# One load per image and a newly placed image stretch in an attention-plus-experts kernel

## The chip, the cores and the metric

The kernel runs on one core of a Trainium2 chip. Its engines work side by side, each through its own list of instructions in order: PE (TensorE, matrix products), DVE (VectorE), ACT (ScalarE), POOL (GpSimd) and SP (SyncE, which only issues DMA). They wait for each other through semaphores. The metric is the device time of one execution in microseconds (us); the median of several runs counts.

## What is computed

16 images of 128 channels x 1024 tokens pass through a channel attention and then a mixture of experts, each with a residual:

```python
x = x + conv_ref(ln_c(x), gamma, beta, W_qkv, temperature, W_out, b_out, 8)   # per image: layer norm, q, k, v,
                                                                             # l2 norms, softmax(q k^T * 8), @ v, @ W_out
t = to_tokens(x)                                                             # 16 * 1024 tokens of 128 channels
t = t + ffn_ref(ln_t(t), Wg, bg, W1, b1, W2, b2)                             # 8 experts, 128 -> 512 -> 128
x = from_tokens(t, x)

# ffn_ref
top_w, top_i = top_k(xf @ Wg + bg, 2); top_w = softmax(top_w)
for e in range(8):
    out = out + w_dense[:, e:e+1] * (gelu(xf @ W1[e] + b1[e]) @ W2[e] + b2[e])
```

## The kernel before, in words

There are three stretches.

**Image stretch** (`phase1`). Each image goes through about forty pieces: PE turns it so that tokens stand on partitions (`x_turn`), DVE takes the moments (`ln1`), ACT makes the seed of the inverse root (`rstd1`), DVE refines it (`nb1`), ACT normalises (`xhat`). PE forms the Gram matrix of the channels (`gram`), turns the normalised image back (`t_turn`), multiplies the Gram matrix with the q and k weights (`gw`). From that come the scores, the norms of q and k (`ss`, `rnorm`, `qk`), the softmax and one 128x128 matrix for the image. `y` applies it, `x2` on DVE adds the residual, `x2_turn` on PE turns the sum and computes the gate's logits. Then follow a second layer norm (`ln2`, `rstd2`, `nb2`, `lg`), the two best experts (`top`), the ranks within each expert, and `rows`, which writes into `slot` where each token's two copies go. POOL sends the copies to the DRAM array `rows` by 16 indirect DMAs per image (`send_0` to `send_3`). SP stores the sum to the DRAM array `x2d`.

The order of the pieces on each engine comes from a table of numbers: `PLACE` gives a place within a schedule that repeats every `PERIOD` = 41.0, which holds two images. `phase1` sorts the pieces of each engine by place. The places are not times: only their order counts, and each piece still waits for its semaphores. Three turns are written out, five run in a loop, two are written out again. Extras are put among the pieces: the constants, and for each of the eight experts a split of its weights into a high part (ACT, L687 and L688) and a low part (DVE, L991 and L993), at 0.4 and 0.45 of a period and then every 0.3 periods. ACT issues the loads of further weights between them.

Every image is loaded twice by SP: into `x_cm`, two buffers, for the first turn, and into `x_res`, two buffers, for the residual. The sum overwrites `x_res`.

**Expert stretch** (`phase2`). A table in SBUF says how many pairs of tiles (2 x 384 tokens) each expert has. The loops run to bounds that each engine reads from it into registers, eight reads (`value_load`). Every engine does the first tile pair's opening work and reads its bounds after it. SP loads the rows, PE multiplies, ACT applies the gelu, DVE scales, POOL scatters the results to `outs`. SP brings the sums back from `x2d` meanwhile.

**Result stretch** (`phase3`). For each image SP loads its two expert results per token (1 MiB) into one of two buffers `z`; DVE adds them (`z_add`), PE turns the sum (`result_turn`), DVE adds the image (`result`), ACT issues the store. It is a loop over pairs of images, each piece for both images of a pair before the next piece.

Of the kernel before, what the change touches and what calls it, by code (L numbers as in the profile page):

```python
# [60 lines left out]
PERIOD = 41.0  # L61
PLACE = dict(
    x_turn=0.0, ln1=13.1, rstd1=15.7, nb1=17.9, xhat=19.3, t_turn=16.7, tcm=24.6, gram=15.6, gram_out=23.6, gw=17.6,
    gwk=27.9, wgw=31.8, scores=29.1, sct=39.4, ss=37.8, rnorm=38.8, qk=44.8, scm=33.0, softmax_in=45.4, exps=43.3,
    softmax_out=49.5, n=40.0, n_out=47.7, m=44.4, m_out=48.5, y=49.0, x2=56.2, x2_turn=49.8, ln2=65.4, rstd2=61.7,
    nb2=68.7, lg=69.3, xf_a=75.3, xf_b=66.6, top=70.1, gate_exp=74.3, ranks=68.2, rows=75.3, send_0=53.4,
    send_1=58.4, send_2=63.5, send_3=68.5)
BUFFERS = 8
W_IMAGES = 4 * HID // TOKENS
# [14 lines left out]
def build(nc, x, ln_gamma, ln_beta, W_qkv, temperature, W_out, b_out, Wg, bg, W1, b1, W2, b2, out, rows, outs, x2d):  # L84
    ctx = ExitStack()
    with ctx:
# [6 lines left out]
        def sem(name):  # L93
# [27 lines left out]
        x_cm, t_rows, x_res, scratch = ([images[:, 2 * i + par, :] for par in range(2)] for i in range(BUFFERS // 2))  # L121
# [47 lines left out]
        z = sb2("z", [P, SUBS, TOP, C])  # L169
        image = lambda n: images[:, bass.ds(n, 1), :].rearrange("p n t -> p (n t)")  # L170
# [34 lines left out]
        x_loaded, xr_loaded, x2_stored, w_staged, xg_loaded, outs_sent, z_loaded = map(  # L205
            sem2, ("x_loaded", "xr_loaded", "x2_stored", "w_staged", "xg_loaded", "outs_sent", "z_loaded"))
# [17 lines left out]

        def phase1(engine, pieces, extra=()):


            split = [(divmod(PLACE[name] + par * PERIOD / 2, PERIOD), par, fn) for name, fn in pieces for par in range(2)]
            order = sorted(((at, int(stage), par, fn) for (stage, at), par, fn in split), key=lambda piece: piece[0])
            stages = int(PLACE["send_3"] / PERIOD + 0.5)  # L230
            pairs = IMAGES // 2

            def turn(r):
                todo = [(at, fn, (r - stage) * 2 + par, par) for at, stage, par, fn in order]
                todo += [(place - r * PERIOD, fn, 0, 0) for place, fn in extra
                         if isinstance(r, int) and r * PERIOD <= place < (r + 1) * PERIOD]
                for _, fn, n, par in sorted(todo, key=lambda piece: piece[0]):
                    if not isinstance(n, int) or 0 <= n < IMAGES:
                        fn(n, par)

            for r in range(stages + 1):
                turn(r)
            with engine.Fori(stages + 1, pairs) as r:
                turn(r)
            for r in range(pairs, pairs + stages):
                turn(r)

        def phase2(engine, turn):

            engine.wait_ge(S["table_ready"], 2)  # L250
            lasts = [engine.value_load(table[0:1, e:e + 1], min_val=LEAST * (e + 1) - 1, max_val=E * (MOST + 1))
                     for e in range(E)]
# [24 lines left out]
        def _(sp):  # L277
            def load_x(n, par):
                sp.dma_start(x_cm[par][:, :], x_v[n]).then_inc(x_loaded[par], 16)

            def load_residual(n, par):
                sp.dma_start(x_res[par][:, :], x_v[n]).then_inc(xr_loaded[par], 16)

            def store_x2(n, par):
                sp.wait_ge(S["x2_turned"], n + 1)
                sp.dma_start(x2d[n], x_res[par][:, :]).then_inc(x2_stored[par], 16)

            load_x(0, 0)
            load_x(1, 1)
# [11 lines left out]
            for par in range(2):  # L301
                load_residual(par, par)
            for e in range(2):
                load_weights(sp, e)
            for par in range(2):
                sp.wait_ge(S["x_turned"], par + 1)
                load_x(2 + par, par)

            def x2_of_turn(r):
                for par in range(2):  # L310
                    store_x2((r - 1) * 2 + par, par)
                for par in range(2):
                    sp.wait_ge(x2_stored[par], r * 16)
                    load_residual(r * 2 + par, par)

            with sp.Fori(1, IMAGES // 2 - 1) as r:
                for par in range(2):
                    sp.wait_ge(S["x_turned"], r * 2 + (par + 1))
                    load_x(r * 2 + (par + 2), par)
                x2_of_turn(r)  # L320
            x2_of_turn(IMAGES // 2 - 1)
            for par in range(2):
                store_x2(IMAGES - 2 + par, par)
# [36 lines left out]
            sp.wait_ge(S["table_ready"], 2)  # L360
# [8 lines left out]
            for par in range(2):  # L369
                sp.wait_ge(x2_stored[par], 16 * IMAGES // 2)  # L370
            all_pairs = phase2(sp, turn)
# [4 lines left out]
            def load_z(n, par):  # L376
                sp.dma_start(z[par][:, :, :, :].rearrange("p s k c -> p (s k c)"), outs_v[n]).then_inc(z_loaded[par], 16)
# [13 lines left out]
        def _(pe):  # L391
# [13 lines left out]
            def x_turn(n, par):  # L405
                pe.wait_ge(x_loaded[par], (n - par) * 8 + 16)
                if not (isinstance(n, int) and n == 0):
                    pe.wait_ge(S["tcm_ready"], n)
                turn_all(pT, lambda s: x_cm[par][:, sub_of(s)], SUBS, S["x_turned"])
# [62 lines left out]
            def x2_turn(n, par):  # L472
# [6 lines left out]
                for s in range(SUBS):  # L479
                    mm = pe.matmul(x2_tm[par][s], x_res[par][:, sub_of(s)], ident_wg[:, :], start=True, stop=True)  # L480
# [69 lines left out]
            def turn_constants(n, par):  # L550

                pe.wait_ge(S["vecs_loaded"], 16 * 3)
                pe.transpose(pM[1][:, 0:P], vecs, ident[:, :])
                pe.wait_ge(S["fold_steps"], FOLD_STEPS)
                for g in range(GROUPS):
                    v0 = 2 * INNER + g * P
                    pe.matmul(pM[1][:, sub_of(1 + g)], wqkv[:, v0:v0 + P], fold[:, :], start=True, stop=True)
                pe.matmul(pM[1][:, 3 * P:3 * P + E], centre[:, :], wg[:, :], start=True, stop=True)
                pe.matmul(pM[0][:, :], fold[:, :], wqkv[:, 0:2 * INNER], start=True, stop=True).then_inc(S["consts_turned"], 1)

            pe.wait_ge(S["pool_consts"], POOL_CONSTS)
            phase1(pe, chain, extra=[(PLACE["x_turn"] + 0.01, turn_constants)])

            pe.wait_ge(S["rows_ready"], IMAGES)
# [5 lines left out]
            phase2(pe, turn)  # L570
# [12 lines left out]
        def _(act):  # L583
# [85 lines left out]
            def constants(n, par):  # L669
                act.wait_ge(S["consts_turned"], 1)  # L670
                act.activation(cols[:, :], pM[1][:, 0:P], ACT.Copy).then_inc(S["consts_out"], 1)
                act.activation(flat(wvT[:, :, :]), pM[1][:, P:(1 + GROUPS) * P], ACT.Copy).then_inc(S["consts_out"], 1)
                act.activation(wqk[:, :], pM[0][:, :], ACT.Copy).then_inc(S["consts_out"], 1)
                act.activation(ident_wg[:, C:SPAN], pM[1][:, 3 * P:3 * P + E], ACT.Copy).then_inc(S["consts_out"], 1)
# [48 lines left out]
            def turn(g, e, next_e, next_g0):  # L723
# [12 lines left out]
                if more:  # L736
# [5 lines left out]
            phase1(act, chain, extra=[(PLACE["xhat"] + 0.01, constants)] + [(PERIOD * (0.4 + e * 0.3), weight_hi(e)) for e in range(E)]  # L742
                   + [(PERIOD * (0.5 + e * 0.3), load_more_weights(e + 2)) for e in range(E - 2)])

            act.preload_act_table_set("gelu_and_others")
            for j in range(2):
                x_hi(0, j)
# [3 lines left out]
            phase2(act, turn)  # L751
# [10 lines left out]
        def _(ve):  # L762
# [102 lines left out]
            def x2_out(n, par):  # L865
                ve.wait_ge(S["y_done"], n + 1)
                ve.wait_ge(xr_loaded[par], (n - par) * 8 + 16)
                ve.scalar_tensor_tensor(x_res[par][:, :], pX2[:, :], BOUT, x_res[par][:, :], ALU.add, ALU.add)\
# [105 lines left out]
            def constants(n, par):  # L974
# [6 lines left out]
                ve.wait_ge(S["copied"], COPIES)  # L981
                ve.wait_ge(S["consts_out"], 4)
# [214 lines left out]
```

## Time and profile before

| | us |
|---|---|
| median of 3 runs (962.48 to 968.98) | 966.73 |
| the profiled execution | 969.48 |
| its span in the trace | 967.7 |
| busy in the span: PE / DVE / ACT / POOL | 739.2 / 661.6 / 537.9 / 554.4 |

The profile is of one execution; its span leaves out some 1.8 us around it. Times in the trace run from the span's start. In a timeline row the first number is the start, the second the length, and brackets at the end give the time that the engine stood idle before the instruction and what ended it; "issue" means that nothing the profile shows was waited for. Register reads and waits are no busy time. A line number is that of the kernel before.

### The profile page before, as it was taken

The page shows a single profiled execution, that of the slowest core. Times are in us where ns is not written, and L with a number is a line of the kernel's source. Part 1 is how long each engine was busy: PE and PEld are TensorE (multiplying, and loading weights), DVE is VectorE, ACT ScalarE, POOL GpSimd, SP SyncE. Part 2 cuts the span into 40 slices and gives each one's busy share as a digit, 9 for nine tenths or more (in the row PEclk, how much of TensorE's full clock was granted, in tenths as well). Part 3 has the DMA queues.
Part 4 walks back from the last instruction along what each step waited for, and adds up shares of the span by engine and source line. Part 5 has one row for each costly group of instructions (what it writes and reads, how often), then busy time and mean ns, then how long its engine had stood idle before and what let it go on. Part 6 is the DMA issues. An engine that isn't in the chain of part 4 may idle for free.

```text
span 967.7 us, 17571 instructions
## 1 busy us (share of the span) xinstructions
PE 739.2 (76%) x4193; PEld 668.7 (69%) x4193; DVE 661.6 (68%) x2132; ACT 537.9 (56%) x1195; POOL 554.4 (57%) x552
## 2 busy tenths in 40 slices
PE   3568778767767650079999999999999999993443
PEld 2456666556545530079999999999999999993332
DVE  2378788978778654057777777777777677773544
ACT  2455455546555422057777777777777677871000
POOL 1006677777777777516666757667766666664000
PEclk9797797979887865589999999999999999997555
DMA  5226244343342323112334243243526222423997
GB/s 181 65 80 199 94 138 146 127 144 126 110 161 75 122 82 135 62 43 83 114 85 155 85 148 87 79 156 86 161 83 193 75 85 80 143 90 132 346 330 262
DMA packets 53320, 124.61 MB, mean 129 GB/s; under 512 B 13081, under 2 KB 29250, under 8 KB 51234
## 3 DMA queue, kind: packets, MB, share of 16 engines
q1 hardware_dynamic: 29858, 77.09, 26.0%
q0 software_dynamic: 17088, 35.55, 10.7%
q10 hardware_dynamic: 6336, 11.54, 3.3%
q8 instruction: 14, 0.23, 0.1%
q14 instruction: 24, 0.20, 0.1%
HBM read 65.35 MB, written 58.79 MB: 128 GB/s over the span
## 4 chain that ended last, share of the span: by engine, by line
PE 50%; POOL 18%; DMA 10%; issue 8%; DVE 8%; ACT 4%; SPq 1%; POOLq 1%; DVEq 0%; ACTq 0%
POOL rows L1131 17%; PE pR L395 7%; DMA z<-outs 7%; PE pM L400 6%; PE pM L401 6%; PE pM L402 6%; PE pT L400 3%; PE pT L402 3%; PE pT L401 3%; PE pX L402 3%; PE pX L400 3%; PE pX L401 3%; DMA xg<-rows 2%; DVE stats L771 1%; PE pM L422 1%
## 5 line engine op out<-in xcount | busy, mean ns | idle before, releaser
L1151 POOL DMA_INDIRECT outs<-y_tm,orow x276 | 304.0, 1101 | 174.9 <-DVE y_tm L1064 112.8
L1131 POOL DMA_INDIRECT rows<-f_tm,slot x256 | 246.6, 963 | 154.6 <-DVE slot L956 78.2
L1036 DVE TENSOR_TENSOR hl<-t_cm,hh 128x768 fp32r<-128x768 f32 x184 | 176.8, 961 | 51.3 <-ACT hh L716 48.1
L400 PE MATMUL pM<-hh,weights 128*128 128x384 f32 x368 | 128.4, 349 | 0.0
L401 PE MATMUL pM<-hl,weights 128*128 128x384 f32 x368 | 124.4, 338 | 0.0
L402 PE MATMUL pM<-hh,weights 128*128 128x384 f32 x368 | 124.1, 337 | 0.0
L706 ACT ACTIVATE t_cm<-pT,cols 128x384 f32<-128x384 f32 x184 | 97.2, 578 | 46.5 <-PE pT L402 41.5
L706 ACT ACTIVATE t_cm<-pX,cols 128x384 f32<-128x384 f32 x184 | 97.0, 573 | 0.0
L716 ACT ACTIVATE hh<-t_cm 128x768 fp32r<-128x768 f32 x92 | 77.9, 847 | 31.1 <-PE pM L402 25.7
L1024 DVE TENSOR_TENSOR xl<-pR,xh 128x384 fp32r<-128x384 f32 x92 | 51.3, 557 | 53.9 <-ACT xh L697 53.3
L395 PE MATMUL pR<-ident,xg 128*128 128x128 f32 x276 | 47.8, 283 | 43.3 <-DMA xg<-rows 39.9
L697 ACT ACTIVATE xh<-pR 128x384 fp32r<-128x384 f32 x92 | 45.2, 491 | 45.8 <-PE pR L395 40.1
L401 PEld LDWEIGHTS pM<-hl,weights 128*128 128x128 f32 x368 | 69.6, 189 | 0.0
L400 PEld LDWEIGHTS pM<-hh,weights 128*128 128x128 f32 x368 | 69.6, 189 | 0.0
L402 PEld LDWEIGHTS pM<-hh,weights 128*128 128x128 f32 x368 | 69.5, 189 | 0.0
L721 ACT ACTIVATE y_cm<-pM,cols 128x384 f32<-128x384 f32 x92 | 53.6, 582 | 28.1 <-PE pM L402 28.1
L400 PE MATMUL pT<-xh,weights 128*128 128x384 f32 x184 | 67.0, 364 | 2.3 <-DVE xl L1024 2.3
L395 PEld LDWEIGHTS pR<-ident,xg 128*128 128x128 f32 x276 | 32.0, 144 | 50.3 <-issue 46.6
L1064 DVE TENSOR_TENSOR y_tm<-pR,wrow 128x384 f32<-128x384 f32 x92 | 51.0, 555 | 18.9 <-PE pR L395 18.9
L402 PE MATMUL pT<-xh,weights 128*128 128x384 f32 x184 | 63.0, 342 | 0.0
L401 PE MATMUL pT<-xl,weights 128*128 128x384 f32 x184 | 62.9, 342 | 0.0
L402 PE MATMUL pX<-xh,weights 128*128 128x384 f32 x184 | 62.2, 338 | 0.0
(185 smaller groups left out, 1605.3 us busy)
## 6 DMA issues: line engine op xcount, KB each, us to landing
xg<-rows SPq DMA_DIRECT2D x92, 198.0 KB
images<-in_x SPq DMA_DIRECT2D x32, 512.0 KB, 4.2
z<-outs SPq DMA_DIRECT2D x16, 1024.0 KB, 7.9
x2d<-images SPq DMA_DIRECT2D x16, 512.0 KB
images<-x2d SPq DMA_DIRECT2D x16, 512.0 KB
out<-images ACTq DMA_DIRECT2D x16, 512.0 KB, 7.8
rows<-z SPq DMA_DIRECT2D x16, 396.0 KB, 3.2
outs<-y_tm,orow POOLq DMA_INDIRECT x276
```

The lines of the kernel that those rows point to most:

```text
L395: mm = pe.transpose(dst[:, sub_of(s)], src(s), ident[:, :])
L400: pe.matmul(dst, ah, bh, start=start, stop=False)
L401: pe.matmul(dst, ah, bl, start=False, stop=False)
L402: return pe.matmul(dst, al, bh, start=False, stop=stop)
L706: act.activation(h[half][:, tile_of(k)], pU[half * HALF + k], ACT.Gelu, bias=B1(e, half * HALF + k)).then_inc(S["gelu_done"], 1)
L716: act.activation(hh[half][:, :], h[half][:, 0:HALF * TILE], ACT.Copy).then_inc(S["hi_by_act"], 1)
L721: act.activation(y_cm[j][:, :], pD[j], ACT.Identity, bias=B2(e)).then_inc(S["y_out"], 1)
L1024: ve.tensor_tensor(xl[j][:, :], pX, xh[j][:, :].bitcast(F32), ALU.subtract).then_inc(S["xl_ready"], 1)
L1036: ve.tensor_tensor(hl[half][:, :], h[half][:, 0:HALF * TILE], hh[half][:, :].bitcast(F32), ALU.subtract)\
L1064: ve.tensor_tensor(y_tm[j][:, :, :], pY.rearrange("p (s c) -> p s c", c=C), over_last(wrow[:, of], C), ALU.mult)\
L1131: po.indirect_dma_start(rows[:, :], bass.IndirectOffsetOnAxis(ap=slot[par][:, k, s:s + 1], axis=0), f_tm[par][:, s, :], None).then_inc(row ...
L1151: po.indirect_dma_start(outs[:, :], bass.IndirectOffsetOnAxis(ap=orow[j][:, s:s + 1], axis=0), y_tm[j][:, s, :], None).then_inc(outs_sent[ ...
```

## The change

- `x_cm` is now a ring of four buffers, `x_res` is gone: an image is loaded once, the residual is added in place, the sum is stored from there. Image n is loaded when image n-4 has been stored.
- All 16 images are written out, without a loop. Images 0 and 1 have places of their own, image 2 gives the pattern of the others, 20.5 apart. The weight splits stand 20.5 apart too, the first at 57.3.
- The folded constants go through the accumulator `pX2` in place of `pM`; the Gram matmul of the first two images does not wait for their copies, the next matmul does. DVE's copies that wait for them moved from `nb1` of image 0 to just ahead of its `ss`.
- The eight table reads stand directly behind the image stretch on every engine.
- `z` has six buffers, four of them in the place of experts' weights, and SP loads up to six ahead. The result stretch is written out image by image.

```diff
-        x_cm, t_rows, x_res, scratch = ([images[:, 2 * i + par, :] for par in range(2)] for i in range(BUFFERS // 2))
+        t_rows, scratch = ([images[:, X_BUFFERS + 2 * i + par, :] for par in range(2)] for i in range(2))
+        x_cm = lambda n: images[:, n % X_BUFFERS, :]
...
+        z_all = z + [images[:, n:n + 2, :].rearrange("p n (s k c) -> p (n s) k c", k=TOP, c=C) for n in range(IMAGES, BUFFERS + E * W_IMAGES, 2)]
...
+HALF_PERIOD = 20.5
+PLACE_0 = dict(
+    x_turn=15.16, ln1=-10.09, rstd1=0.86, nb1=-1.84, xhat=10.00, t_turn=21.44, tcm=19.40, gram=19.80, gram_out=10.19,
...
+WEIGHTS_AT, WEIGHTS_LO = 57.3, 5.8
...
+        def place(name, n):
+
+            return (PLACE_0, PLACE_1, PLACE_2)[min(n, 2)][name] + max(n - 2, 0) * HALF_PERIOD
+
         def phase1(engine, pieces, extra=()):
...
+            order = [(place(name, n), fn, n) for n in range(IMAGES) for name, fn in pieces]
+            order += [(at, fn, 0) for at, fn in extra]
+            for _, fn, n in sorted(order, key=lambda piece: piece[0]):
+                fn(n, n % 2)
...
         def phase3(engine, *pieces):

-            with engine.Fori(0, IMAGES // 2) as r:
+            for n in range(IMAGES):
                 for piece in pieces:
-                    for par in range(2):
-                        piece(r * 2 + par, par)
+                    piece(n, n % 2)
...
+            for n in range(X_BUFFERS, IMAGES):
+                store_x2(n - X_BUFFERS)
+                sp.wait_ge(x2_stored[n % X_BUFFERS], n // X_BUFFERS * 16)
+                load_x(n)
...
             for n in range(IMAGES):
-                sp.wait_ge(S["z_added"], n + 1)
-                load_z(n, n % 2)
+                if n >= len(z_all):
+                    sp.wait_ge(S["z_added"], n - len(z_all) + 3)
+                load_z(n)
...
             def gram_mm(n, par):
                 pe.wait_ge(S["xhat_ready"], (n + 1) * SUBS)
-                if early(n):
-                    pe.wait_ge(S["consts_out"], 4)
-                else:
+                if not early(n):
                     pe.wait_ge(S["m_ready"], n - 1)
...
             def gw_mm(n, par):
                 pe.wait_ge(S["gram_ready"], n + 1)
+                if early(n):
+                    pe.wait_ge(S["consts_out"], 4)
...
-            pe.wait_ge(S["rows_ready"], IMAGES)
+            lasts = last_turns(pe)
             pe.wait_ge(S["w_lo"], 2 * E)
             for j in range(2):
                 xg_turn(j, j)
             for u in range(2):
                 up(0, 0, u)
-            phase2(pe, turn)
+            phase2(pe, lasts, turn)
...
-            phase1(ve, chain, extra=[(PLACE["ln1"] + 0.01, folded), (PLACE["nb1"] + 0.01, constants)] + [(PERIOD * (0.45 + e * 0.3), weight_lo(e)) for e in range(E)])
+            phase1(ve, chain, extra=[(place("nb1", 0) + 0.005, folded), (place("nb1", 0) + 0.01, constants), (place("ss", 0) - 0.01, softmax_constants)]
+                   + [(WEIGHTS_AT + e * HALF_PERIOD + WEIGHTS_LO, weight_lo(e)) for e in range(E)])
             expert_table()
+            lasts = last_turns(ve)
```

How the order moves, at three places. The first is ACT at the start of the program; `z0` holds staged weights, `images` written from `pT` is the normalised image 0, and `cols` to `ident_wg` are the copied constants. Before:

```order
L594 ACTIVATE seed10<-var10,tiny 128x8
L596 ACTIVATE seed10<-seed10 128x8
L687 ACTIVATE weights_49<-z0 128x512
L688 ACTIVATE weights_49<-z0 128x512
L586 ACTIVATE images<-pT,nb10,rstd10 128x128 x8
L671 ACTIVATE cols<-pM1 128x128
```

Now:

```order
L588 ACTIVATE seed10<-var10,tiny 128x8
L590 ACTIVATE seed10<-seed10 128x8
L580 ACTIVATE images<-pT,nb10,rstd10 128x128 x8
L665 ACTIVATE cols<-pX2 128x128
L666 ACTIVATE wvT<-pX2 128x256
```

The weight split of expert 0 has left the place between the seed and the normalisation of image 0.

The second is DVE from the refined scale of image 1 (`nb11`) to the scaling of q and k of image 0 (`rsquare0` and on). Before:

```order
L819 SCALAR_TENSOR_TENSOR nb11<-mom11,rstd11 128x8
L821 TENSOR_SCALAR nb11<-nb11 128x8
L991 TENSOR_TENSOR weights_49<-z0,weights_49 128x512
L993 TENSOR_TENSOR weights_49<-z0,weights_49 128x512
L836 TENSOR_TENSOR rsquare0<-rseed0 128x4
L838 TENSOR_TENSOR rsquare0<-rsquare0,ss0 128x4
```

Now:

```order
L816 SCALAR_TENSOR_TENSOR nb11<-mom11,rstd11 128x8
L818 TENSOR_SCALAR nb11<-nb11 128x8
L833 TENSOR_TENSOR rsquare0<-rseed0 128x4
L835 TENSOR_TENSOR rsquare0<-rsquare0,ss0 128x4
L837 SCALAR_TENSOR_TENSOR rnorm0<-rsquare0,rseed0 128x4
```

A pair of subtractions that make a weight's low part stood between them and is gone; four such pairs stood ahead of the residual sum of image 0, now none does.

The third is DVE in the result stretch; `f_tm0` and `f_tm1` take the sums of two expert results, `images` the results. Before, one turn of the loop:

```order
L1109 TENSOR_TENSOR f_tm0<-z0 128x8x128
L1107 REGISTER_ALU
L1109 TENSOR_TENSOR f_tm1<-z1 128x8x128
L1112 REGISTER_ALU
L1113 ISA
L1113 TENSOR_TENSOR images<-pT,images 128x1024
L1112 REGISTER_ALU
L1113 ISA
L1113 TENSOR_TENSOR images<-pX2,images 128x1024
```

Now, the first three images:

```order
L1110 TENSOR_TENSOR f_tm0<-z0 128x8x128
L1114 TENSOR_TENSOR images<-pT,images 128x1024
L1110 TENSOR_TENSOR f_tm1<-z1 128x8x128
L1114 TENSOR_TENSOR images<-pX2,images 128x1024
L1110 TENSOR_TENSOR f_tm0<-images 128x8x128
L1114 TENSOR_TENSOR images<-pT,images 128x1024
```

The two sums of a pair stood together; now each sum is followed by the result of the same image.

## Rows read from the trace of the kernel before

**Rows 1.** Windows: busy us and instructions of PE, PEld, DVE, ACT, POOL; PEclk, DMA share, GB/s
```profile
396.00:408.00 12.00, 0.00 (x0) 0.00 (x0) 0.00 (x0) 0.00 (x0) 7.70 (x9) 0.50 0.15 51
```

**Rows 2.** POOL's scatter line: ns min/median/max; its waits (us, times); timeline (start, us)
```profile
L1131 POOL DMA_INDIRECT rows<-f_tm,slot x256: 954/958/1162, 77.4 to 405.2; - x128
  issue: 76.4, 251
77.35 1.03 POOL L1131 DMA_INDIRECT rows<-f_tm,slot  x1 [73.38 <-DVE slot L956]
```

**Rows 3.** Timelines of ACT, PE and DVE, first 70 us: start, us, instruction, [idle before]
```profile
16.29 0.63 ACT L687 ACTIVATE weights<-z 128x512 fp32r<-128x512 f32 x1 [6.70 <-DMA z<-in_L_ffn_W]
17.34 2.88 ACT L586 ACTIVATE images<-pT,nb,rstd 128x128 f32<-128x128 f32 x8
12.98 2.05 PE L559 MATMUL pM<-images,fold 128*128 128x512 f32 x2
21.36 3.75 PE L422 MATMUL pM<-images 128*128 128x128 f32 x16 [6.33 <-ACT ident_wg L674]
28.02 1.07 PE L395 MATMUL pT<-ident,images 128*128 128x128 f32 x8 [0.34 <-ACT t_cm L619]
31.04 1.67 DVE L771 BATCH_NORM_STATS2 stats<-pT 128x6 f32<-128x128 f32 x8
39.06 0.69 DVE L991 TENSOR_TENSOR weights<-z,weights 128x512 fp32r<-128x512 f32 x1 [4.00 <-ACT weights L688]
40.27 0.16 DVE L836 TENSOR_TENSOR rsquare<-rseed 128x4 f32<-128x4 f32 x1
50.72 1.98 PE L469 MATMUL pX<-t_cm,mmat 128*128 128x512 f32 x4 [0.37 <-ACT mmat L648]
53.85 1.28 DVE L868 SCALAR_TENSOR_TENSOR images<-pX,cols,images 128x1024 f32<-128x1024 f32 x1
64.12 0.69 DVE L991 TENSOR_TENSOR weights<-z,weights 128x512 fp32r<-128x512 f32 x1 [3.79 <-ACT weights L688]
67.01 0.22 DVE L914 TENSOR_TENSOR lg<-lg,bgB 128x64 f32<-128x64 f32 x1
```

**Rows 4.** Timeline of DVE, 76 to 121 us: three slots and a weight split
```profile
76.23 0.17 DVE L956 CAST slot<-slotf 128x16 uint32<-128x16 f32 x1
97.23 0.20 DVE L956 CAST slot<-slotf 128x16 uint32<-128x16 f32 x1
104.02 0.69 DVE L991 TENSOR_TENSOR weights<-z,weights 128x512 fp32r<-128x512 f32 x1 [4.00 <-ACT weights L688]
120.75 0.17 DVE L956 CAST slot<-slotf 128x16 uint32<-128x16 f32 x1
```

**Rows 5.** Timelines of PE and DVE at the start of the expert stretch
```profile
418.11 0.53 PE L395 MATMUL pR<-ident,xg 128*128 128x128 f32 x3 [1.59 <-issue]
424.11 0.17 DVE L1051 SCALAR_TENSOR_TENSOR wpart<-mark 128x6 f32<-128x6 f32 x1 [5.00 <-issue]
425.21 0.44 PE L400 MATMUL pT<-xh,weights 128*128 128x384 f32 x1 [2.34 <-DVE xl L1024]
```

**Rows 6.** Result stretch: one window (columns as rows 1), timeline of DVE and PE
```profile
900.00:910.00 10.00, 4.31 (x19) 3.67 (x20) 4.96 (x5) 0.00 (x0) 0.00 (x0) 0.67 0.98 355
891.43 1.22 DVE L1109 TENSOR_TENSOR f_tm<-z 128x1024 f32<-128x1024 f32 x1 [11.28 <-DMA z<-outs]
959.82 1.23 DVE L1109 TENSOR_TENSOR f_tm<-z 128x1024 f32<-128x1024 f32 x1 [3.48 <-DMA z<-outs]
961.10 1.97 PE L395 MATMUL pX<-ident,f_tm 128*128 128x128 f32 x8 [2.74 <-DVE f_tm L1109]
963.22 1.23 DVE L1113 TENSOR_TENSOR images<-pX,images 128x1024 f32 x1 [1.03 <-PE pX L395]
```

**Rows 7.** SP's waits (us, times, longest), and the page's DMA issues of images
```profile
SPq L282 <- DMA x2d<-images: 16.7, 7, 4.7
images<-in_x SPq DMA_DIRECT2D x32, 512.0 KB, 4.2
```

More of the change, by code:

```diff
@@ L223, in early, with last_turns, phase2 @@
             return isinstance(n, int) and n < 2
+        def place(name, n):
+            return (PLACE_0, PLACE_1, PLACE_2)[min(n, 2)][name] + max(n - 2, 0) * HALF_PERIOD
         def phase1(engine, pieces, extra=()):
[L228 to L248, printed above, removed]
+            order = [(place(name, n), fn, n) for n in range(IMAGES) for name, fn in pieces]
+            order += [(at, fn, 0) for at, fn in extra]
+            for _, fn, n in sorted(order, key=lambda piece: piece[0]):
+                fn(n, n % 2)
+        def last_turns(engine):
             engine.wait_ge(S["table_ready"], 2)
-            lasts = [engine.value_load(table[0:1, e:e + 1], min_val=LEAST * (e + 1) - 1, max_val=E * (MOST + 1))
-                     for e in range(E)]
+            return [engine.value_load(table[0:1, e:e + 1], min_val=LEAST * (e + 1) - 1, max_val=E * (MOST + 1))
+                    for e in range(E)]
+        def phase2(engine, lasts, turn):
             g0 = 0
@@ L300, in _ @@
                              temperature[hd:hd + 1].partition_broadcast(DH)).then_inc(S["consts_loaded"], 16)
-            for par in range(2):
-                load_residual(par, par)
+            for n in range(2, X_BUFFERS):
+                load_x(n)
             for e in range(2):
                 load_weights(sp, e)
[L305 to L323, printed above, removed]
+            for n in range(X_BUFFERS, IMAGES):
+                store_x2(n - X_BUFFERS)
+                sp.wait_ge(x2_stored[n % X_BUFFERS], n // X_BUFFERS * 16)
+                load_x(n)
+            for n in range(IMAGES - X_BUFFERS, IMAGES):
+                store_x2(n)
             def load_rows(e, pair, j):
@@ L359, in _ @@
             sp.wait_ge(S["fill_ready"], 2)
-            sp.wait_ge(S["table_ready"], 2)
+            lasts = last_turns(sp)
             for e in range(2):
@@ L368, in _, with load_z @@
                 load_rows(0, 0, j)
-            for par in range(2):
-                sp.wait_ge(x2_stored[par], 16 * IMAGES // 2)
-            all_pairs = phase2(sp, turn)
+            for stored in x2_stored:
+                sp.wait_ge(stored, 16 * IMAGES // X_BUFFERS)
+            all_pairs = phase2(sp, lasts, turn)
             outs_v = outs[0:TOP * ALL, :].rearrange("(n p s k) c -> n p (s k c)", s=SUBS, p=P, k=TOP)
-            def load_z(n, par):
-                sp.dma_start(z[par][:, :, :, :].rearrange("p s k c -> p (s k c)"), outs_v[n]).then_inc(z_loaded[par], 16)
+            def load_z(n):
+                b = n % len(z_all)
+                sp.dma_start(z_all[b][:, :, :, :].rearrange("p s k c -> p (s k c)"), outs_v[n]).then_inc(z_loaded[b], 16)
             for e in range(E):
@@ L479, in x2_turn @@
                 for s in range(SUBS):
-                    mm = pe.matmul(x2_tm[par][s], x_res[par][:, sub_of(s)], ident_wg[:, :], start=True, stop=True)
+                    mm = pe.matmul(x2_tm[par][s], x_cm(n)[:, sub_of(s)], ident_wg[:, :], start=True, stop=True)
                 mm.then_inc(S["x2_turned"], 1)
@@ L741, in _ @@
             act.wait_ge(S["pool_consts"], POOL_CONSTS)
-            phase1(act, chain, extra=[(PLACE["xhat"] + 0.01, constants)] + [(PERIOD * (0.4 + e * 0.3), weight_hi(e)) for e in range(E)]
-                   + [(PERIOD * (0.5 + e * 0.3), load_more_weights(e + 2)) for e in range(E - 2)])
+            weights_at = lambda e: WEIGHTS_AT + e * HALF_PERIOD
+            phase1(act, chain, extra=[(place("xhat", 0) + 0.01, constants)] + [(weights_at(e), weight_hi(e)) for e in range(E)]
+                   + [(weights_at(e) + WEIGHTS_LO + 2.0, load_more_weights(e + 2)) for e in range(E - 2)])
             act.preload_act_table_set("gelu_and_others")
+            lasts = last_turns(act)
             for j in range(2):
@@ L750, in _ @@
                 hi(0, u)
-            phase2(act, turn)
+            phase2(act, lasts, turn)
             def store(n, par):
@@ L1170, in _ @@
                         allow_small_or_imprecise_dtypes=True).then_inc(S["pool_consts"], 1)
-            phase1(po, chain, extra=[(PERIOD * 2.9, zero_rows)])
-            phase2(po, turn)
+            phase1(po, chain, extra=[(place("send_0", IMAGES - 3) - 0.01, zero_rows)])
+            phase2(po, last_turns(po), turn)
 INPUTS = ("x", "L0_conv_ln_gamma", "L0_conv_ln_beta", "L0_conv_W_qkv", "L0_conv_temperature", "L0_conv_W_out",
```

76 lines of the change are left out of this document (43 added, 33 removed).

## The prediction

> **What bounds the kernel now.** I read the 40 slices first. PE is at nine tenths only in the middle (the expert stretch, about 410 to 883 us). Ahead of it lies the image stretch, behind it the result stretch, and neither is a PE stretch. The windows come next: from 396 to 408 us no engine but POOL does anything [rows 1]. So the expert stretch waits for POOL's last scatter. In the chain of waits the longest single line is also POOL's scatter of token rows. Its own rows [rows 2]: 256 sends, each 0.958 us and 0.304 us (76.4 / 251) of issue, so 1.262 us; 16 sends for an image, 20.2 us per image. The first starts at 77.35, after 73.38 us of waiting for the first slot numbers, the last at 405.2. These 327.8 us are 255 x 1.262 = 321.8 plus 6.0 of extras. 3.3 of them is one wait: the third image's slots came 23.5 us after the second's (120.75 less 97.23), where POOL needs 20.2 [rows 4]. Hence the image stretch ends at (first send) + 321.8 + (extras). Only two things shorten it: an earlier first send, fewer gaps behind it.
>
> **The first send.** I followed image 0 through the rows of ACT, DVE and PE [rows 3]. Four times it stands behind expert weights that were put between its own steps. ACT is free at 9.59 (16.29 less 6.70 of waiting for a weight tile to land) and begins the normalisation only at 17.34. DVE is free at 35.06 but waits 4.00 for ACT to split a weight, so the scaling of q and k starts at 40.27. The residual sum (53.85) stands behind another split though its matmul ended at 52.70. The second layer norm waits 3.79 more at 64.12. The new order puts the first split behind the residual sum of image 0, and the Gram matmul no longer waits for the copied constants. Walked again with the old durations:
> - Scale and shift now stand ahead of the folding of constants: five small instructions behind 9.59, about 1 us (an estimate), so 10.6; normalised at 10.6 + 2.88 = 13.5. The constants' matmuls end at 12.98 + 2.05 = 15.03; the Gram matmul starts there and not at 21.36.
> - The turn of image 1 started 6.66 after it (28.02 less 21.36): 21.7, done 22.8. Its statistics follow at once, 22.85 for 31.04; from there to the point where DVE was free, 35.06, are 4.02 us, and two small constants (0.4) come in: q and k scaled from 27.3 (was 40.27).
> - From there to the output matmul it is 50.72 - 40.27 = 10.45. The Gram matmul of image 1 now waits some 0.6 for its normalisation, which used to be done early: 38.4, done 40.3. The residual sum follows directly (was 53.85).
> - DVE needs 67.01 - 53.85 = 13.16 from it to the top-two step, 4.1 of it waiting (3.79 and some 0.3). The same list stands there now, with one split too: 9.1, and 0.4 for waits I cannot see: 49.8.
> - Top-two to first send: 77.35 - 67.01 = 10.34, so 60.1. **17.2 us earlier.**
> Bounds: 3.75 for a Gram matmul is what PE needed at 21.36, 1.98 for an output matmul at 50.72. Taken at the other of the two clock levels, a group of this size would differ by about 1.7 (an estimate, just under half of 3.75). Three groups that turn out slower make 65, two that turn out faster make 57.
>
> **The gaps behind it.** An image must be ready every 20.2 us. The slots of images 1 and 2 came 21.0 (from 76.23) and 23.5 after those before them [rows 4]. The first of these intervals held two weight splits (1.2 each, from 39.06 to 40.27 for a pair), now one: 19.8. The second held 4.00 of waiting for one: 19.5. Both are under 20.2, with half a microsecond to spare, so POOL should be fed while one split per image is done, and better after the eighth. Extras: the 2.7 that are no wait for the third image stay, and I allow 1.3 of new waits: 4.0 for 6.0. End of the sends: 60.1 + 321.8 + 4.0 = 385.9 for 405.2: **19.3 earlier**. Bounds of the new waits: none, or 1 us for each of eight images.
>
> A rule speaks against putting more splits under the sends. The Trainium skill (SBUF — State Buffer, "Who interferes with whom") says that a VectorE instruction with both inputs in SBUF shares a read path with GpSimd and that the one who comes first makes the other wait. The splits are such instructions; by the rule the fourteen that are now under the sends could cost up to 14 x 0.69 = 9.7 us. The trace does not bear it out: splits already run under sends (one at 104.02), and no send took over 1.162, so at most 0.2 apiece [rows 2, 4]. I put it at nothing, its price is among the rivals.
>
> **One load for two.** 16 loads of 512 KB go; they gain nothing, since the stretch ends with POOL's sends, and a load took 4.2 us beside them [rows 7]. What is new is a circle: image n is loaded when image n-4 has been stored. Waits for a store were 16.7 us in 7 and at most 4.7, so store and load take 7 to 10 us together. In the order on PE one whole image's cycle of 20.2 us and the first steps of the next lie between the turned sum of image n-4 and the turn of image n; I take 25. Hidden; what stands behind the waiting load on SP is only the next store, 20 us later.
>
> **Early table reads.** After the last send, row loads, two turns and two half products, every engine read eight table entries. DVE stood 5.00 us for that, PE 1.59, then another 2.34 for DVE's output [rows 5]. In the new code the reads stand right behind the table. From 396 on at the latest DVE is through with it and POOL still sends for 9 us and more [rows 1, 2]: covered. PE's idle time goes: 1.59 + 2.34 = **3.9**. Bounds: 1.6 (PE's own) to 5.0 (DVE's whole). SP's eight reads now stand ahead of the filling of spare rows; about 5 us of the same cover. Were the cover gone, the 5 us would come back. POOL's own reads stay behind its sends, its next work waits for a whole turn of the expert loop.
>
> **Six result buffers, loops written out.** DVE works half of the time there (4.96 of 10 us) and DMA 0.98 of it, at 355 GB/s [rows 6]; more buffers look like a gain. But the written-out code changes the order on DVE: sum, result, sum, result, where a pair used to go sum, sum, result, result. The result needs PE's turn of that very sum, so nothing overlaps: 1.28 from sum to PE (959.82 to 961.10), 2.12 to the result (963.22), 1.23 for it: 4.63 per image, 74.1 for 16. Today it is 891.43 to 964.45: 73.0. DVE starts back to back instructions up to 0.1 early, so I take half of the 1.1: **0.5 later**. Bounds: 2.1 gained (16 images of 1.5 MiB, 25.2 MB, at 355 GB/s are 70.9) to 1.1 lost.
>
> **Sum**: 19.3 + 3.9 - 0.5 = 22.7 off the profiled execution's 969.48 (its span 967.7 and 1.8 around it): 946.8. That execution was 2.75 above the median of the runs, so **944** as a median.
>
> **Rivals.**
> - *DVE cannot feed POOL* (0.15). For: the interval with 4.00 of waiting was 23.5, and ACT still has to split ahead of DVE. Against: the two corrected intervals. At 21.5 instead of 20.2 for eight images 10 us are lost: 954.
> - *The result stretch falls to its DMA floor* (0.10), if PE's turns got its faster clock level; against: PE stays below half busy there, and the granted clock was 0.67 in that stretch [rows 6]. 944 - 2.6 = 941.
> - *Splits stop the sends* (0.04): 944 + 9.7 = 954; against it the longest send.
> - *Slower: the circle of four* (0.03). Load and store together would have to take over 25 us before it counts, and to lose all 22.7 over twelve images about 1.9 us each. Since a circle spans four images that means 33 us and more, against 7 to 10. From there on the kernel is slower than before: 967 at 33 us, 979 at 37.
> - *My forecast*: 0.68, and for it the four waits behind weights, which no other work of image 0 needs.
>
> **Numbers.** The ends: best, 57 for 60.1, no new waits, 5.0 and 2.1: about 936; worst short of the rivals, 65, 8 of waits, 1.6 and 1.1 lost: 959. I leave out a tenth at either side: 935 to 955. The likeliest case alone: 938 to 950. One per cent (9.7 us) is about what a measurement of this kernel can tell from no change. Under 957 lie the forecast, the floor and most of the two cases at 954: 0.90; within one per cent 0.07, slower 0.03.
>
> **What would show it.** First send at about 60 and the last at about 386; a wait of a few tenths for slots after the first image; PE without the 1.59 and DVE without the 5.00 behind the first products; sums and results alternating every 4.6 us, no wait for loads after the second image. Wrong if the first send is past 66, if the POOL rows show waits for slots of over 1 us in each image, or if the result stretch ends well under 70 us.

## The result, and the profile after

| us | before | after |
|---|---|---|
| median of 4 runs | 967.86 (962.48 to 969.29) | **939.89** (939.62 to 940.05) |
| the profiled execution | 969.48 | 940.03 |
| its span | 967.7 | 938.3 |

The ratio is 0.9721 (95% interval 0.9682 to 0.9759): about 28 us faster, where 22.7 were predicted. 944 stands beside 939.9, inside the range of 935 to 955. The two spans differ by 29.4 us, and four pieces hold all of it:

| piece | how read | predicted | measured |
|---|---|---|---|
| first send | 77.35 to 57.70 | 17.2 | 19.65 |
| gaps behind it | last send 405.18 to 384.34, less the first piece | 2.1 | 1.2 |
| expert stretch | PE's first row turn to its last product: 467.8 to 460.7 | 3.9 | 7.0 |
| result stretch | SP's first result load to the end: 81.34 to 79.76 | -0.5 | 1.6 |

The page of after, its first part (busy us, share of the span, instructions):

```profile
PE 718.1 (77%) x4193; PEld 659.0 (70%) x4193; DVE 657.7 (70%) x2132; ACT 534.1 (57%) x1195; POOL 558.2 (59%) x552
```

PE is 21 us less busy with the same number of matmuls; its mean granted clock was 0.884, before 0.863.

**Image stretch.** POOL's scatter line of after, with what its idle time ended on; it answers to [rows 2]:

```profile
L1132 POOL DMA_INDIRECT rows<-f_tm,slot x256: 954/958/1396, 57.7 to 384.3; - x128
  issue: 79.3, 254
  DVE slot L952: 54.0, 2
```

Of the 54.0 us of waiting for slots 53.72 lie ahead of the first send. The one other wait put down to slots is of 0.31, no longer than the usual 0.30 of issue; the 3.42 and 0.79 of before are gone. The timeline of image 0 in after, which answers to [rows 3]: normalised, Gram, the turn of image 1, the norms of q and k, the output matmul, the residual sum, top-two, first send:

```profile
10.62 2.90 ACT L580 ACTIVATE images<-pT,nb,rstd 128x128 f32<-128x128 f32 x8 [1.04 <-DVE nb L818]
14.75 3.26 PE L414 MATMUL pM<-images 128*128 128x128 f32 x16
20.08 1.06 PE L389 MATMUL pT<-ident,images 128*128 128x128 f32 x8 [0.34 <-ACT t_cm L613]
25.13 0.15 DVE L833 TENSOR_TENSOR rsquare<-rseed 128x4 f32<-128x4 f32 x1
35.60 1.98 PE L463 MATMUL pX<-t_cm,mmat 128*128 128x512 f32 x4 [0.37 <-ACT mmat L642]
37.62 1.28 DVE L864 SCALAR_TENSOR_TENSOR images<-pX,cols,images 128x1024 f32<-128x1024 f32 x1 [0.34 <-PE pX L463]
46.70 0.22 DVE L910 TENSOR_TENSOR lg<-lg,bgB 128x64 f32<-128x64 f32 x1
57.70 1.03 POOL L1132 DMA_INDIRECT rows<-f_tm,slot  x1 [53.72 <-DVE slot L952]
```

The walk had 10.6, 15.03, 21.7, 27.3, 38.4, 40.3, 49.8 and 60.1 there. The waits behind weights have gone.

**Result stretch.** Windows of after (columns as [rows 1]; they answer to [rows 6]), then DVE's waits (us, times, longest) and one period of its timeline:

```profile
890.00:900.00 10.00, 3.88 (x16) 3.13 (x16) 5.75 (x6) 0.00 (x0) 0.00 (x0) 0.50 1.03 429
910.00:920.00 10.00, 4.92 (x22) 4.18 (x22) 4.71 (x4) 0.00 (x0) 0.00 (x0) 0.50 0.53 218
920.00:930.00 10.00, 4.33 (x19) 3.18 (x17) 5.27 (x5) 0.00 (x0) 0.00 (x0) 0.50 0.26 105
```

```profile
DVE images L1114 <- PE pX L389: 17.0, 8, 2.1
DVE images L1114 <- PE pT L389: 17.0, 8, 2.1
DVE f_tm L1110 <- DMA z<-outs: 11.1, 1, 11.1
```

```profile
898.08 1.23 DVE L1114 TENSOR_TENSOR images<-pX,images 128x1024 f32<-128x1024 f32 x1 [2.12 <-PE pX L389]
899.22 1.22 DVE L1110 TENSOR_TENSOR f_tm<-images 128x1024 f32<-128x1024 f32 x1
902.56 1.23 DVE L1114 TENSOR_TENSOR images<-pT,images 128x1024 f32<-128x1024 f32 x1 [2.12 <-PE pT L389]
```

Here is something that I had not expected. With six loads queued the transfers run at 429 GB/s, not 355, and are nearly done by 915 us. From then on DMA is a quarter to a half busy. DVE waits for PE in every one of the 16 images, 34 us in all, and after the first image for no load. Result to result is 4.48 us. The stretch now stands on the order sum, result, sum, result, and no longer on transfers.

### The profile page after: what moved, and what is told of

Its sections match the earlier page's. It is cut to its first block, busy times and chain, and to the rows that moved or that the text cites. A ratio compares the mean times of both kernels' runs of the same rounds, so it can differ in the third digit from the quotient of the medians.

```text
span 938.3 us, 16680 instructions
## 1 busy us (share of the span) xinstructions
PE 718.1 (77%) x4193; PEld 659.0 (70%) x4193; DVE 657.7 (70%) x2132; ACT 534.1 (57%) x1195; POOL 558.2 (59%) x552
## 4 chain that ended last, share of the span: by engine, by line
PE 54%; POOL 24%; issue 12%; DVE 4%; DMA 3%; ACT 2%; SPq 1%; POOLq 1%; ACTq 0%; DVEq 0%
POOL rows L1132 24%; PE pR L389 7%; PE pM L394 7%; PE pM L395 7%; PE pM L396 7%; PE pT L394 3%; PE pT L396 3%; PE pT L395 3%; PE pX L396 3%; PE pX L394 3%; PE pX L395 3%; PE pT L389 3%; DVE f_tm L1110 2%; DMA xg<-rows 2%; PE pX L389 2%
## 5 line engine op out<-in xcount | busy, mean ns | idle before, releaser
L1152 POOL DMA_INDIRECT outs<-y_tm,orow x276 | 307.3, 1114 | 164.6 <-DVE y_tm L1062 100.2
L1132 POOL DMA_INDIRECT rows<-f_tm,slot x256 | 247.0, 965 | 133.3 <-issue 79.3
L474 PE MATMUL pX<-ident_wg,images 128*128 128x136 f32 x192 | 38.8, 374 | 38.1 <-DVE images L864 37.8
L394 PE MATMUL pT<-xh,weights 128*128 128x384 f32 x184 | 66.4, 361 | 0.0
L474 PEld LDWEIGHTS pX<-ident_wg,images 128*128 128x128 f32 x192 | 34.1, 263 | 42.4 <-DVE images L864 42.4
```

The lines of the kernel that those rows point to most:

```text
L394: pe.matmul(dst, ah, bh, start=start, stop=False)
L474: mm = pe.matmul(x2_tm[par][s], x_cm(n)[:, sub_of(s)], ident_wg[:, :], start=True, stop=True)
L1132: po.indirect_dma_start(rows[:, :], bass.IndirectOffsetOnAxis(ap=slot[par][:, k, s:s + 1], axis=0), f_tm[par][:, s, :], None).then_inc(row ...
L1152: po.indirect_dma_start(outs[:, :], bass.IndirectOffsetOnAxis(ap=orow[j][:, s:s + 1], axis=0), y_tm[j][:, s, :], None).then_inc(outs_sent[ ...
```

## Experiments

Each of these kernels is the changed one with the edit that is shown. Where an interval stands, it is the ratio to the kernel before on the same chip (its medians there: 965.0 to 965.4 us). The change's 939.89 was measured beside a median of 967.86 of the kernel before, so a difference of 1 or 2 us from it shows nothing by itself.

### Result stretch: order and buffers

Pairs again (sum, sum, result, result), six buffers:

```diff
-            for n in range(IMAGES):
+            for r in range(IMAGES // 2):
                 for piece in pieces:
-                    piece(n, n % 2)
+                    for par in range(2):
+                        piece(r * 2 + par, par)
```

> The changed kernel with its result stretch by pairs again (sum, sum, result, result), six result buffers kept. Theory A (the alternating order on VectorE bounds the stretch: 4.48 us per image of which 2 x 2.12 us is waiting for TensorE's turn; with six loads queued the transfers run at 400 to 429 GB/s, so that 25.2 MB need only about 60 us): the stretch from the first result load to the end falls from 79.8 to 64 to 70 us, time 925 to 931, against 939.9 of the changed kernel. Theory B (the prediction's floor of 70.9 us at 355 GB/s holds, the order of VectorE's work is hidden by it): within 2 us of the changed kernel, 938 to 941.

Alternating, two buffers:

```diff
-        z_all = z + [images[:, n:n + 2, :].rearrange(...) for n in range(IMAGES, BUFFERS + E * W_IMAGES, 2)]
+        z_all = z
```

> The changed kernel with two result buffers instead of six, the alternating order kept. Theory A (the chain of VectorE and TensorE at 4.48 us per image is the bound, so the four further buffers hold loads that nobody waits for): within 1 us of the changed kernel, 939 to 941. Theory B (it is the deeper queue of loads that gave the 1.6 us of the result stretch, two loads in flight move 333 to 355 GB/s): 942 to 949, with VectorE waiting for its loads at most images.

Both edits:

> The changed kernel with before's result stretch: by pairs and with two buffers, but written out instead of looped. If order and buffers together gave the 1.6 us by which the stretch is shorter, 941 to 942; if writing the loop out gave it, 940, as the changed kernel; if six buffers alone or pairs alone are good and this is the bad corner, well above e1_pairs (925 to 931).

The sum one image ahead of the result, with six and with two buffers:

```diff
-            phase3(ve, z_add, result)
+            z_add(0, 0)
+            for n in range(IMAGES):
+                if n + 1 < IMAGES:
+                    z_add(n + 1, (n + 1) % 2)
+                result(n, n % 2)
```

> The changed kernel with VectorE's sum one image ahead of its result (sum(n+1), result(n)), six buffers. Then VectorE works while TensorE turns: 1.28 + 1.08 us of work per image is 38 us for 16 images, TensorE 31 us, so the transfers are what is left. Theory A (transfers at 400 to 429 GB/s): 925 to 930 and within 2 us of e1_pairs, since both stand on the same floor of about 60 us plus the last result and its store. Theory B (floor of 70.9 us at 355 GB/s): 938 to 941.

> The changed kernel with VectorE's sum one image ahead of its result, but two result buffers. It tells the order apart from the depth of the queue of loads: with the order right and two loads in flight the stretch stands on the transfers. If two in flight reach only 333 to 355 GB/s, the floor of 70.9 us plus the last result leaves 935 to 940; if the queue's depth doesn't matter, as e8_ahead.

Measured, in us; the stretch is from the first result load to the end of the span:

| order | two buffers: time, stretch | six buffers: time, stretch |
|---|---|---|
| alternating | 941.11, 80.6 | 939.89 (the change), 79.8 |
| pairs | 939.24, 79.6 | **924.98**, 65.2 (0.9571, 0.9547 to 0.9595) |
| sum ahead | 938.69, 80.1 | **924.27**, 64.9 (0.9571, 0.9547 to 0.9595) |

Theory A holds for order (pairs and sum ahead with six buffers, 15 us under the change). But neither theory had the table as a whole: six buffers alone give at most about 1 us beside the alternating order, a better order alone at most about 2 beside two buffers, and the two together give 15 us. The waits say why. DVE's waits of the alternating order with two buffers, first:

```profile
DVE images L1114 <- PE pX L389: 17.0, 8, 2.1
DVE images L1114 <- PE pT L389: 17.0, 8, 2.1
DVE f_tm L1110 <- DMA z<-outs: 11.6, 2, 11.1
```

Then of sum ahead with two buffers, who waited for the result loads (us, times), and one window:

```profile
  DVE f_tm L1110: 44.4, 16
```

```profile
890.00:900.00 10.00, 3.88 (x16) 3.14 (x16) 4.72 (x4) 0.00 (x0) 0.00 (x0) 0.50 0.98 348
```

And the same window of sum ahead with six buffers, with DVE's waits:

```profile
890.00:900.00 10.00, 4.94 (x21) 3.79 (x20) 5.61 (x6) 0.00 (x0) 0.00 (x0) 0.50 1.02 427
```

```profile
DVE f_tm L1110 <- DMA z<-outs: 18.3, 6, 11.1
DVE f_tm L1110 <- DMA images<-outs: 10.6, 8, 1.7
DVE images L1114 <- PE pX L389: 1.0, 1, 1.0
```

Two limits stand at the same height by chance: the alternating chain at 4.48 us per image, and two buffers at 1.5 MiB per 4.5 us. In the alternating order even two buffers keep DVE free of waits for loads (0.5 us behind the first one). With the sum ahead and two buffers it waits for a load in all 16 images. With both limits gone the transfers are the floor, 25.2 MB at some 420 GB/s, 60 us and about 5 around it.

Pairs with two buffers is the stretch of before, only written out: 79.6 us for 81.34, one profiled execution each. The other kernels with two buffers, in this section and the next, took 80.1 to 81.7, so it is not shown that writing it out gave any of the 1.6 us that the stretch gained. In the alternating order six buffers took 79.8 for 80.6, again one execution each.

### Two buffers or two places?

```diff
-        z_all = z + [images[:, n:n + 2, :]... for n in range(IMAGES, BUFFERS + E * W_IMAGES, 2)]
+        z_all = z + [images[:, n:n + 2, :]... for n in range(IMAGES, IMAGES + 4, 2)]   # four
+        z_all = z + [images[:, n:n + 2, :]... for n in range(IMAGES, IMAGES + 2, 2)]   # three
+        z_all =     [images[:, n:n + 2, :]... for n in range(IMAGES, IMAGES + 4, 2)]   # two, elsewhere
```

All with the sum ahead.

> The sum one image ahead, four result buffers (the two of before and two more). Theory Q (the number of loads in flight sets the rate: with two a buffer's round of landing, 8.1 us, and sum, 1.2 us, is 9 us for two images, 4.5 us each): four give a round of up to 15 us at 3.75 us per image, more than a load needs, so the time is that of e8_ahead, 923 to 927. Theory S (not the number but the place or the queue's own start decides): between e10_ahead_two (938.7) and e8_ahead (924.3), 929 to 934.

> The sum one image ahead, three result buffers. Theory Q: a round of 9 us for three buffers leaves 3.0 us per image, under the 3.75 us that 1.5 MiB take at 420 GB/s, so three are nearly enough: 924 to 929. If a load's landing grows with the number in flight all the way, so that the rate hardly moves: 933 to 938.

> The sum one image ahead, two result buffers, both of them where the further four lie, none where before's two lie. Theory Q (number): as e10_ahead_two, 937 to 941, transfers at 310 to 350 GB/s. Theory S (place): well under it, 924 to 932.

Measured: four 924.58 (0.9591, 0.9548 to 0.9634), three 925.64 (0.9593, 0.9550 to 0.9635), two elsewhere 941.16 (0.9761, 0.9716 to 0.9807). It is the number; the place does nothing. The window of three buffers, and then of two elsewhere:

```profile
890.00:900.00 10.00, 4.76 (x21) 3.65 (x20) 6.19 (x6) 0.00 (x0) 0.00 (x0) 0.50 1.02 426
```

```profile
890.00:900.00 10.00, 3.60 (x16) 3.08 (x16) 4.72 (x4) 0.00 (x0) 0.00 (x0) 0.50 0.97 341
```

The third buffer is worth 13 to 16 us, the fourth to sixth about 1. With two, a load takes 8.1 us from issue to landing (median, sum ahead) and its buffer is summed in 1.2, some 9 us for a round, 4.5 for each image. The profile shows the DMA engines 0.97 and 0.98 busy all the while.

### The weight splits

All splits and the loads behind them back among images 0 to 4:

```diff
+HI_AT = (9.9, 19.8, 31.3, 55.9, 66.4, 76.95, 96.6, 101.1)
+MORE_AT = (10.15, 19.85, 45.6, 56.4, 74.95, 80.6)
+LO_AT = (12.3, 12.35, 28.4, 52.9, 64.7, 77.1, 89.8, 97.5)
...
-    [(weights_at(e), weight_hi(e)) for e in range(E)]
+    [(HI_AT[e], weight_hi(e)) for e in range(E)]
```

> The changed kernel with the weight splits of ScalarE and VectorE and the loads behind them back among the pieces of images 0 to 4, at the places where they stood before; ring, constants and the order of all other pieces stay. If the four waits behind weights made the first send late (7.75 + 4.00 and what follows), it moves from 57.7 back to 73 to 76 us and the time to 955 to 958. If instead the image pieces' new order, the constants' own place in PSUM or the single load of each image made it early, the first send stays under 63 us and the time under 946. If it moves to between, the rest of the 19.65 us belongs to the new order.

Measured: 963.01 (0.9972, 0.9954 to 0.9990), 23.1 over the changed kernel; the sends run from 78.0 to 407.4. The theory holds, its size was too small: of the change's gain 0.3% is left. POOL's scatter line, one row of ACT, and the two waits of POOL for slots behind its first send:

```profile
L1133 POOL DMA_INDIRECT rows<-f_tm,slot x256: 952/958/1346, 78.0 to 407.4; - x128
16.07 0.63 ACT L683 ACTIVATE weights<-z 128x512 fp32r<-128x512 f32 x1 [6.49 <-DMA z<-in_L_ffn_W]
```

```profile
99.64 0.95 POOL L1133 DMA_INDIRECT rows<-f_tm,slot  x1 [1.04 <-DVE slot L953]
122.17 0.96 POOL L1133 DMA_INDIRECT rows<-f_tm,slot  x1 [2.62 <-DVE slot L953]
```

The first send is 20.3 later, which is the whole of the 19.65 gained; so the new order of the other pieces, the single load and the constants' new place bring no earlier first send as long as the splits stand in the way. The waits for slots come back too. What each would bring without the splits was not tried one by one.

### The early table reads

```diff
         def phase2(engine, lasts, turn):
+            lasts = lasts or last_turns(engine)
...
-            lasts = last_turns(pe)
+            pe.wait_ge(S["rows_ready"], IMAGES)
...
-            phase2(pe, lasts, turn)
+            phase2(pe, None, turn)
```

(so on the other engines)

> The changed kernel with the eight reads of the table of last turns back behind the first half products on every engine, as before. By the prediction's term (1.59 + 2.34 us) 943.8; by the comparison of the two traces (opening 1.30 us shorter, first turn 4.08 us shorter) 945.3; if the 1.64 us that one later turn, behind an expert's end, became shorter hang on the reads as well, 947. If the reads were hidden: 940.

Measured: 943.08 (0.9759, 0.9719 to 0.9799), 3.2 over the changed kernel; nearest to the prediction's 3.9, and under the 5.4 (1.30 + 4.08) of the two traces. Rows of DVE at the first and the third tile pair of late reads, with the reads between them:

```profile
391.87 0.56 DVE L1022 TENSOR_TENSOR xl<-pR,xh 128x384 fp32r<-128x384 f32 x1 [35.51 <-ACT xh L692]
...
404.14 0.17 DVE L1049 SCALAR_TENSOR_TENSOR wpart<-mark 128x6 f32<-128x6 f32 x1 [4.65 <-issue]
...
413.31 0.56 DVE L1022 TENSOR_TENSOR xl<-pR,xh 128x384 fp32r<-128x384 f32 x1 [0.21 <-ACT xh L692]
```

Of after, the same two points:

```profile
390.79 0.56 DVE L1022 TENSOR_TENSOR xl<-pR,xh 128x384 fp32r<-128x384 f32 x1 [35.11 <-ACT xh L691]
...
408.71 0.56 DVE L1022 TENSOR_TENSOR xl<-pR,xh 128x384 fp32r<-128x384 f32 x1 [0.22 <-ACT xh L691]
```

And of before:

```profile
411.59 0.56 DVE L1024 TENSOR_TENSOR xl<-pR,xh 128x384 fp32r<-128x384 f32 x1 [34.51 <-ACT xh L697]
...
434.88 0.56 DVE L1024 TENSOR_TENSOR xl<-pR,xh 128x384 fp32r<-128x384 f32 x1 [0.18 <-ACT xh L697]
```

21.44 us against 17.92: 3.5 for the reads. Before needed 23.29; of its further 1.85, 1.6 lie in the second tile pair (10.35 us, with late reads 8.75), and there PE's clock differs. Before, PE stood 2.34 us [rows 5], and in the next 5 us its granted clock was 0.66, so between the two levels of 1.2 and 2.4 GHz:

```profile
425.00:430.00 5.00, 4.79 (x20) 4.70 (x21) 3.65 (x9) 1.73 (x4) 0.96 (x1) 0.66 0.15 41
```

With late reads in the changed kernel it stood only 0.68, kept 1.00, and did 29 matmuls in such a stretch instead of 20. It stood so short because its half products ended at 404.6, behind the reads; before, they ended 1.2 us ahead of them. So the same reads cost 5.4 in the one execution and 3.5 in the other, as far as one trace of each can tell:

```profile
405.00:410.00 5.00, 4.75 (x29) 4.73 (x30) 4.30 (x10) 3.61 (x8) 0.95 (x1) 1.00 0.20 47
```

### One load for two

```diff
-        x_cm = lambda n: images[:, n % X_BUFFERS, :]
+        x_cm = lambda n: images[:, n % 2, :]
+        x_res = lambda n: images[:, 2 + n % 2, :]
```

(with the second load, its wait and SP's order of before)

> The changed kernel with each image loaded twice again, into two buffers for the transpose and two for the residual, with SyncE's order of before written out; everything else stays. The prediction costs the single load and the circle of four at nothing: within 1 us, 939 to 941. If the 8.4 MB of transfers less let the scatter run with fewer gaps: 941 to 945, the last send later by that. If the circle costs (store and load in a row per image): 936 to 939.

Measured: 940.83 (0.9731, 0.9692 to 0.9771), 0.9 over the change, whose interval it overlaps. The circle and the single load cost and give nothing that can be told here, though HBM reads fell by 8.4 MB.

### Clearing the spare rows

In after, two sends wait longer than the usual 0.30 us, both right behind POOL's clearing of the spare rows:

```profile
321.83 0.78 POOL L1141 MEMSET z<- 128x792 f32 x1
322.69 0.15 POOL L1143 IOTA z<- 128x6 f32 x1
323.44 0.99 POOL L1132 DMA_INDIRECT rows<-f_tm,slot  x1 [0.60 <-issue]
326.26 0.95 POOL L1132 DMA_INDIRECT rows<-f_tm,slot  x1 [1.83 <-issue]
```

```diff
-            phase1(po, chain, extra=[(place("send_0", IMAGES - 3) - 0.01, zero_rows)])
+            phase1(po, chain, extra=[(place("send_0", IMAGES - 2) - 0.01, zero_rows)])
```

> The changed kernel with POOL's clearing of the spare rows (a memset and an iota ahead of the sends of image 13) moved ahead of the sends of image 14. In the changed kernel a send behind it waited 0.60 and the second send 1.83 us of issue, where sends otherwise wait 0.30. If these waits belong to the clearing, both move with it, to about 342 to 347 us, and the sends still end at 384 to 387; if the 1.83 belongs to that point of the written-out code (its instructions being fetched), it stays at 325 to 328 us and only the 0.60 moves. The time: 939 to 942 by either.

One execution, 938.06 (961.79 for one of before beside it). The 0.60 moved with the clearing, to 344.50; the 1.83 did neither what one nor what the other theory said: no send waited over 0.60 us for issue. All the other kernels above, which clear ahead of image 13, have a wait of 1.8 us, so it is no accident of one execution; what made it stays open. It is worth 1.5 us.

## Why the prediction came out as it did

- **What bounds the image stretch** held: the sends run from the first to the last with no wait of over 1.83 us, and the gain of the whole is mostly the shift of the first send.
- **First send** (60.1, measured 57.70): the mechanism was right, as the kernel with early splits shows, and the size 2.4 too small. The term that was off is the turn of image 1. I carried its distance from the Gram matmul, 6.66, over from before; it was 5.33 (14.75 to 20.08). Within it the Gram matmul took 3.26 instead of 3.75, and the turn of image 0 behind it 1.04 instead of 1.91. That turn in before, then in after:

```profile
24.91 1.91 PE L395 MATMUL pT<-ident,images 128*128 128x128 f32 x8
17.84 1.04 PE L389 MATMUL pT<-ident,images 128*128 128x128 f32 x8
```

The granted clock was 1.00 there in both traces, so this is not the change of clock level from which the prediction took its bounds; why both took longer before stays open. By the turn of image 1 the lead over the walk was 1.6 and at the top-two step 3.1; the way from there to the first send gave 0.7 back (11.0 for 10.34).
- **Gaps** (4.0 of extras, measured 326.64 - 321.8 = 4.8): the 1.3 for new waits for slots were nothing. The slots of images 1 and 2 came 18.7 and 20.3 us after those before them, where the prediction had 19.8 and 19.5. Instead two sends waited 1.8 longer in all behind the clearing, a term I did not have; before, the send behind the clearing waited 0.17 for issue.
- **The read path shared by VectorE and GpSimd** was rightly put at nothing: the 256 sends took 247.0 us, before 246.6, though 14 instructions of the splits now run under them, where 6 did before. The Trainium skill (SBUF — State Buffer, "Who interferes with whom") states the rule behind the estimate of 9.7 for GpSimd instructions that read SBUF, and reports a probe in which tensor_tensor, the kind of the splits, did not stall DMAs. The trace agrees with the probe: 0.4 us over 256 sends.
- **One load for two** at nothing: held, by the kernel with two loads.
- **Table reads** (3.9): 3.2 by the medians and 3.5 by the trace. The expert stretch gained 7.0. Of the rest 1.85 lie in the first pairs, where PE's clock fell behind the stall: the term counted how long PE stands, not what its clock does behind it. Another 0.9 lie in one later tile pair at an expert's boundary, which took 13.3 us in before and 12.4 in after. PE waited there for its rows nearly equally long in both, and its clock fell only in before. Its first matmuls behind that wait, and the window from there, in before and then in after:

```profile
750.41 0.90 PE L395 MATMUL pR<-ident,xg 128*128 128x128 f32 x3 [2.18 <-DMA xg<-rows]
750.40:753.00 2.60, 2.58 (x9) 2.59 (x10) 1.38 (x5) 0.58 (x1) 1.99 (x3) 0.50 0.17 58
724.39 0.55 PE L389 MATMUL pR<-ident,xg 128*128 128x128 f32 x3 [2.22 <-DMA xg<-rows]
724.40:727.00 2.60, 2.60 (x16) 2.60 (x17) 0.70 (x4) 1.41 (x3) 2.15 (x2) 1.00 0.15 52
```

In the other kernels above, which have the same code there, this pair took 10.8 to 13.7, so its 0.9 cannot be put down to the change. The last 0.7 is spread over other pairs.
- **Result stretch** (0.5 later, measured 1.6 earlier): here the step failed that set the bound. "25.2 MB, at 355 GB/s are 70.9" took a rate measured with two loads in flight, at 0.98 busy, for what DMA can do; three or more loads give 420 to 429 in most windows, 60 us. The range of that term therefore ended at 2.1 gained, where a different order shows 15. The Trainium skill (DMA: Bandwidth & Descriptors, "Measured (HBM→SBUF, 128 partitions, SWDGE, issued from GpSimd)") has transfers of 1 MB at 341 GB/s and of 16 MB at 425. The windows above, of loads that SP issues and stores that ACT issues, come to the same two levels, 341 to 348 for two loads of 1 MiB in flight and 426 to 429 for more of them; here the number in flight tells them apart, and no run here varies the size. The chain itself was nearly right: 4.63 per image was 4.48, with 3.34 for 3.40 from a sum to its result and 1.14 for 1.23 from there to the next sum. These come in every image, 2.4 us for 16, where the prediction took off 0.6 in all.
- **Of the rivals** none came. The floor's rival named the right stretch and the wrong reason: the floor is 60 us and was not what held.

So the sum, 22.7 against 29.4 between the two profiled executions, was short by terms that erred to the same side: 2.4 in the first send, some 3 in the expert stretch, 2.1 in the result stretch, against 0.9 less in the gaps.

## What to carry to other kernels

A DMA share near 1 says how long the engines were occupied, not that they can move no more (0.98 at 348 GB/s here, 1.02 at 427): before a rate is used as a floor, see how many transfers were in flight, and try one more buffer. An edit with two parts can hide what each is worth: the six buffers were worth 15 us, and the order in which the loop was written out gave them back, so look at what engine order a written-out loop makes where pairs used to overlap. Work that is needed only later and waits for slow loads (here weight splits) does not belong among the first steps of the stretch that everything else waits for.

## What the runs showed of the hardware

- Loads of 1 MiB: 323 to 377 GB/s with two buffers, 388 to 429 with three or more, stores included, at a DMA share of 0.91 to 0.99 against 1.00 to 1.03 (windows of 10 us from 870 to 910). Which two buffers did not matter.
- PE that had stood 2.34 us ran the next 5 us at a granted clock of 0.66; one that had stood 0.68 stayed at 1.00. The length of the stand alone does not settle it: behind 2.18 us the next 2.6 us ran at 0.50 in before, behind 2.22 us at 1.00 in after. In the result stretch the granted clock is 0.50 in nearly every window, whatever the order, so a turn of 8 matmuls takes 1.94 to 1.97 us.
- Eight table reads hold DVE for 4.65 to 5.00 us, some 0.6 each.
